# Attention of 32 images: score tiles of 32 queries by 4 heads, and probabilities transposed in 32x32 blocks on VectorE

## What was changed

A score tile now holds 32 queries of 4 heads in its 128 rows, so 273 tokens, padded to 288, make 9 blocks by 2 head groups, 18 tiles, two to each of nine turns, with no tile for odd queries. ScalarE scales both tiles of a turn. VectorE then turns both in one instruction, in 32x32 blocks: a block of 128 partitions by 32 keys becomes 32 keys of 4 heads by 32 queries, so it is multiplied with values repeated for four heads. TensorE's transposes, ScalarE's copies out of PSUM and GpSimd's and TensorE's work on the odd keys are gone. The partner features of the rotation are no longer projected a second time: the features are reordered so that partners stand 64 partitions apart, and a DMA swaps the halves of the sine product. All stages are given to other turns; the loop over images has a longer head and tail. The expert stage's code is the same.

```diff
-FULL = N // 128
-RT = N - FULL * 128
-NU = NH + 1
+KB = 32
+NB = -(-N // KB)
+NPAD = NB * KB
+HR = 128 // KB
+NG = NH // HR
+NU = NG * NB // 2
...
 # TensorE
-            def probs_T(i, u):
...
-                        last = tr(PS[:, TB, at:at + 128], E[:, (u - 1) % EB, t, keys], idn[:])
...
             def scores(i, par, u):
...
+                    g, block = divmod(2 * u + t, NB)
...
+                    last = mm(PS[:, 2 * ((par + u) % 2) + t, 0:N],
+                              qs[:, g, block].rearrange("p a n -> p (a n)"), kT[:, par, 0:N],
+                              start=True, stop=True)
...
+            def weighted(i, par, n):
+                if n == 0:
+                    pe.wait_ge(S["probsT"], NU * i + NU // 2 + 1)
+                    pe.wait_ge(S["vp"], 3 * i + 3)
...
+                for m in (2 * n, 2 * n + 1):
+                    if m == NB:
+                        pe.wait_ge(S["probsT"], NU * i + NU)
+                    last = mm(PS[:, ACC, 0:N], VP[:, par, m // NB, m % NB, :], TA[:, par, m // NB, m % NB, 0:N],
+                              start=(m == 0), stop=(m == 2 * NB - 1))
...
+            def queries(b):
...
+                mm(PS[:, MA, 0:NPAD], wqkv[:, 0:D], xnT[:, :, 0, :], start=True, stop=True).then_inc(S["q_ps"], 1)
+            def keys(b):
...
+                mm(PS[:, MC, 0:NPAD], wqkv[:, D:2 * D], xnT[:, :, 0, :], start=True, stop=True).then_inc(S["k_ps"], 1)
+            def vproj(b, r):
...
+                for n in range(3):
+                    last = mm(PS[:, MC, n * D:(n + 1) * D], xnT[:, 3 * r + n].rearrange("p a n -> p (a n)"),
+                              wqkv[:, 2 * D:3 * D], start=True, stop=True)
...
 # SyncE
+            def swap(j, n):
+                sp.wait_ge(S["sin_k" if n else "sin_q"], j + 1)
+                for h in range(2):
+                    to, of = slice(h * D // 2, (h + 1) * D // 2), slice((1 - h) * D // 2, (2 - h) * D // 2)
+                    sp.dma_start(swapped[to, n, :], rsn[of, n, :]).then_inc(S["swap_k" if n else "swap_q"], 16)
...
 # ScalarE
             def scaled(i, u):
                 act.wait_ge(S["recip"], NU * i + u + 1)
+                for t in range(2):
+                    rows = E[:, u % EB, t, 0:N]
+                    last = nc.scalar.activation(rows, rows, ACT.Copy, scale=rsum[:, u, t:t + 1])
+                last.then_inc(S["probs"], 1)
-            def probsT(i, u):
...
-                    nc.scalar.copy(AT[:, u - 1, :, 0:MQ], PS[:, TB, :].rearrange("p (c q) -> p c q", c=FULL)
-                                   ).then_inc(S["probsT_sb"], 1)
...
 # VectorE
-            def head_probs(i, u):
...
+            def turn(i, par, u):
+                dve.wait_ge(S["probs"], NU * i + u + 1)
...
+                    to = TA[:, par, g, :, t * KB:(t + 2) * KB].rearrange("p b (t n) -> p t b n", t=2)
+                v.transpose(to, E[:, u % EB]).then_inc(S["probsT"], 1)
...
             def step(i, par):      # VectorE's list
                 for u in range(NU):
+                    j, before = done_before(i, u, 1)
+                    if here(j):
+                        row_sums(j, before)
+                    if here(i):
+                        row_max(i, par, u)
+                    j, before = done_before(i, u, 2)
+                    if here(j):
+                        turn(j, par if u >= 2 else 1 - par, before)
+                    if u == 0 and here(i - 3):
+                        top(i - 3)
+                        experts(i - 3)
+                    if u == 1 and here(i - 2):
+                        residual(i - 2, par)
+                    if u == 2 and here(i + 1):
+                        rope_mul(i + 1, 0)
+                    if u == 2 and here(i):
+                        values(i, par, 2)
+                    if u == 3 and here(i - 3):
+                        places(i - 3)
+                    if u in (3, 5) and below(i, 1) and i == 0:
+                        first_weights(u // 4)
...
+                    if u == 4 and here(i + 1):
+                        rope_mul(i + 1, 1)
+                    if u == 6 and here(i + 1):
+                        values(i + 1, 1 - par, 0)
+                    if u == 7 and here(i + 2):
+                        token_stats(i + 2, par)
+                    if u == 8 and here(i + 2):
+                        normed(i + 2, par)
+                    if u == 8 and here(i + 1):
+                        values(i + 1, 1 - par, 1)
+                    if u == 8 and here(i - 2):
+                        logits(i - 2)
...
 # the loop over images
+                for i in range(-2, 6):
+                    step(i, i % 2)
+                with eng.Fori(6, B - 5, 2) as i:
+                    step(i, 0)
+                    step(i + 1, 1)
+                for i in range(B - 4, B + 3):
+                    step(i, i % 2)
```

More of the change, by code:

```diff
@@ L127, in early_fusion_kernel @@
         trb = sb("trb", [R, 2, R], bf16)
-        stage = sb("stage", [128, 2, 2048])
+        half = NG * NB * NPAD
+        turned = sb("turned", [128, 2 * half])
+        TA = turned[:].rearrange("p (u g b n) -> p u g b n", u=2, g=NG, b=NB)
+        stage = turned[:, half:half + NE * FH].rearrange("p (a n) -> p a n", a=2)
         arena = sb("arena", [128, HP * IMG])
         xt = arena[:, 0:2 * QP * NPATCH].rearrange("p (u q n) -> p u q n", u=2, q=QP)
-        H0 = sb("H0", [R, NT, D])
+        H0 = sb("H0", [R, 2, NT, D])
         HB = sb("HB", [R, 2, NT, D])
@@ L139, in early_fusion_kernel @@
         xn = sb("xn", [R, NT, D])
[L140 to L151, removed]
+        xnT = sb("xnT", [D, NB, HR, KB])
+        rc = sb("rc", [D, 2, NPAD])
+        rsn = sb("rsn", [D, 2, NPAD])
+        swapped = sb("swapped", [D, 2, NPAD])
+        qT = sb("qT", [D, NPAD])
+        kT = sb("kT", [D, 2, NPAD])
+        qs = sb("qs", [D, NG, NB, HR, KB])
+        VP = sb("VP", [128, 2, NG, NB, D])
         nmax = sb("nmax", [128, NU, 2])
@@ L200, in early_fusion_kernel @@
         adr = sb("adr", [1, 3, NE])
-        cmp_, cda = (AT[0:1, 2 * i:2 * i + 2].rearrange("p h c n -> p (h c n)")[:, 0:TILES * NE].rearrange(
-            "p (n e) -> p n e", e=NE) for i in range(2))
+        cmp_, cda = (turned[0:1, i * TILES * NE:(i + 1) * TILES * NE].rearrange("p (n e) -> p n e", e=NE)
+                     for i in range(2))
         tio = sb("tio", [1, 2, TILES])
@@ L223, in parts @@
             return [flat[:, i * size:(i + 1) * size].rearrange("p (t d) -> p t d", t=NT) for i in range(count)]
-        flat = dict(a=stage[0:R].rearrange("p a n -> p (a n)"), b=AT[0:R].rearrange("p h c n -> p (h c n)"),
-                    c=VP[0:R].rearrange("p u h c d -> p (u h c d)"))
+        flat = dict(a=turned[0:R, half:2 * half], b=turned[0:R], c=vflat[0:R])
         res = parts(flat["a"], UE // 2, 2 * w) + parts(flat["b"], UE // 2, 2 * w)
@@ L256, in below, with here, done_before, steps @@
             return isinstance(b, int) and b < n
[L258 to L295, removed]
+        def here(i):
+            return not isinstance(i, int) or 0 <= i < B
+        def done_before(i, u, lag):
+            return (i, u - lag) if u >= lag else (i - 1, u - lag + NU)
+        def steps(step):
+            def run(eng):
+                for i in range(-2, 6):
[5 more added lines that the diff above has]
+                    step(i, i % 2)
+            return run
         def slots(eng, total, stages, by_expert=(), ring=UP):
@@ L348, in load, with load_txt, step @@
                 sp.dma_start(xt[:, p], x[b]).then_inc(S[f"x{p}"], 16)
-            def load_txt(b):
-                if below(b, 1):
+            def load_txt(b, par):
+                if below(b, 2):
                     sp.wait_ge(S["setup_gpsimd"], 1)
                 else:
-                    sp.wait_ge(S["xn"], b)
-                    sp.wait_ge(S["hb"], b)
-                sp.dma_start(H0[0:TXT, 2, :], txt[b]).then_inc(S["txt_loaded"], 16)
+                    sp.wait_ge(S["xn"], b - 1)
+                    sp.wait_ge(S["hb"], b - 1)
+                sp.dma_start(H0[0:TXT, par, 2, :], txt[b]).then_inc(S["txt_loaded"], 16)
             load(0, 0)
-            load_txt(0)
-            sp.dma_start(wqkv[:], w_qkvr).then_inc(S["qkv_weights"], 16)
+            sp.dma_start(wqkv[:], w_qkv).then_inc(S["qkv_weights"], 16)
             sp.dma_start(cosT[:], rope).then_inc(S["qkv_weights"], 16)
             load(1, 1)
[L363 to L374, removed]
+            def swap(j, n):
[3 more added lines that the diff above has]
+                    sp.dma_start(swapped[to, n, :], rsn[of, n, :]).then_inc(S["swap_k" if n else "swap_q"], 16)
+            def step(i, par):
+                if here(i - 2):
+                    sp.wait_ge(S["h1"], i - 1)
+                    sp.dma_start(h1_dram[i - 2], H1[:].rearrange("p t d -> p (t d)")).then_inc(S["kept_h"], 16)
+                if here(i + 1):
+                    swap(i + 1, 0)
+                if here(i + 2):
+                    load_txt(i + 2, par)
```

(220 more changed lines are left out.)

401 lines of the change are left out of this document (100 added, 301 removed).

## The program it belongs to

```python
h = concat([patches(x) @ w_tok.T + b_tok, txt], axis=1)              # 32 x 273 x 128
n = layernorm(h)
q, k, v = split(n @ w_qkv.T + b_qkv, 3);  q, k = rope2d(q), rope2d(k)   # 8 heads of 16
logits = einsum('bhid,bhjd->bhij', q, k) * scale
logits = einsum('bhij,gh->bgij', logits, w_pre)                      # heads mixed
attn = softmax(logits, axis=-1)
attn = einsum('bhij,gh->bgij', attn, w_post)                         # heads mixed again
h = h + einsum('bhij,bhjd->bhid', attn, v) @ w_out.T + b_out
h = h + ffn(layernorm(h))        # top 2 of 8 experts, gelu, hidden 512, then a layernorm
```

## The kernel as it stood

| what | value |
|---|---|
| time, median of 3 runs | 1421.75 us (1420.57 to 1422.17) |
| the profiled execution's own time | 1420.51 us |
| its span in the profile | 1418.4 us |
| TensorE (PE) matmuls, busy | 1295.6 us, 91% |
| TensorE weight loads (PEld), busy | 1078.6 us, 76% |
| VectorE (DVE), busy | 904.4 us, 64% |
| ScalarE (ACT), busy | 1026.0 us, 72% |
| GpSimd (POOL), busy | 852.1 us, 60% |

### Its profile

How to read it: one execution, slowest core, us unless ns; L and a number is a source line. 1 busy time by engine, 2 the same in 40 slices (tenths; PEclk the granted TensorE clock), 3 DMA queues, 4 the chain that set the end, 5 groups by cost and what they waited for, 6 DMA issues and landing times.

```text
span 1418.4 us, 34325 instructions
## 1 busy us (share of the span) xinstructions
PE 1295.6 (91%) x8234; PEld 1078.6 (76%) x8235; DVE 904.4 (64%) x3163; ACT 1026.0 (72%) x3008; POOL 852.1 (60%) x1873
## 2 busy tenths in 40 slices
PE   5899999999999999999999999999589999997774
PEld 4677787777788777788777778777589999996321
DVE  3766666776666776666776666775356666664665
ACT  2788887888887888887888887888145555553776
POOL 1126666556666556665556665566846666665676
PEclk9999999999999999999999999999689999998998
DMA  6001111111111011111111111100222222221664
GB/s 255 19 28 32 34 53 37 31 35 31 33 52 36 31 35 31 37 48 36 31 35 31 38 47 36 31 19 14 67 74 80 79 79 82 78 79 56 190 183 112
DMA packets 69187, 82.89 MB, mean 58 GB/s; under 512 B 11204, under 2 KB 59327, under 8 KB 68626
## 3 DMA queue, kind: packets, MB, share of 16 engines
q1 hardware_dynamic: 57264, 57.17, 13.7%
q0 software_dynamic: 11008, 19.06, 4.2%
q10 hardware_dynamic: 866, 6.12, 1.1%
HBM read 52.64 MB, written 30.64 MB: 59 GB/s over the span
## 4 chain that ended last, share of the span: by engine, by line
PE 54%; DVE 18%; POOL 9%; issue 9%; ACT 6%; DMA 1%; DVEq 1%; POOLq 0%; ACTq 0%; SPq 0%
PE PS L1263 10%; PE PS L1415 9%; PE PS L1225 8%; PE PS L1179 6%; PE PS L1243 4%; DVE bst L856 4%; DVE nmax L934 3%; PE PS L1402 3%; PE PS L1403 3%; PE PS L1404 3%; ACT E L686 2%; PE PS L1269 2%; POOL rs L452 2%; DVE xn L881 2%; POOL qT L475 2%
## 5 line engine op out<-in xcount | busy, mean ns | idle before, releaser
L1225 PE MATMUL PS<-kT,qs 128*128 128x273 f32 x1024 | 280.9, 397 | 1.8 <-ACT E L686 1.4
L1263 PE MATMUL PS<-AT,VP 128*128 128x273 f32 x1024 | 278.5, 394 | 0.0
L686 ACT ACTIVATE E<-PS,nmax 128x273 f32<-128x273 f32 x512 | 243.9, 484 | 25.8 <-DVE nmax L934 21.3
L934 DVE TENSOR_REDUCE nmax<-PS 128x2 f32<-128x546 f32 (+1 forms) x288 | 206.8, 718 | 72.2 <-PE PS L1225 72.2
L571 POOL DMA_INDIRECT dram_routed<-xr,slu x192 | 188.9, 984 | 60.6 <-issue 60.6
L1225 PEld LDWEIGHTS PS<-kT,qs 128*128 128x128 f32 x1024 | 184.2, 190 | 35.7 <-issue 2.9
L627 POOL DMA_INDIRECT dram_results<-arena,du x152 | 156.4, 1029 | 64.8 <-issue 64.2
L713 ACT COPY AT<-PS 128x512 f32<-128x512 f32 x256 | 150.2, 587 | 59.0 <-PE PS L1243 59.0
L1263 PEld LDWEIGHTS PS<-AT,VP 128*128 128x128 f32 x1024 | 175.3, 191 | 20.2
L1243 PEld LDWEIGHTS PS<-small,E 128*128 128x128 f32 x1024 | 125.9, 141 | 52.8 <-ACT ATR L720 22.2
L1243 PE MATMUL PS<-small,E 128*128 128x128 f32 x1024 | 156.2, 274 | 8.9 <-ACT ATR L720 8.7
(11 more groups left out here) (181 smaller groups left out, 2741.0 us busy)
## 6 DMA issues: line engine op xcount, KB each, us to landing
arena<-in_x SPq DMA_DIRECT2D x32, 588.0 KB, 3.7
arena<-dram_routed SPq DMA_DIRECT2D x76, 144.0 KB, 2.4
dram_h<-H SPq DMA_DIRECT2D x32, 147.0 KB
w1hl<-dram_h SPq DMA_DIRECT2D x32, 147.0 KB
stage<-dram_results SPq DMA_DIRECT2D x16, 196.0 KB
AT<-dram_results SPq DMA_DIRECT2D x16, 196.0 KB
out<-VP SPq DMA_DIRECT2D x32, 98.0 KB
dram_routed<-xr,slu POOLq DMA_INDIRECT x192, 2.3
```

Source lines behind the costliest of these rows:

```text
L686: nc.scalar.activation(bank, PS[0:rows, 2 * ((par + u) % 2) + t, 0:N], ACT.Exp, bias=nmax[0:rows, u, t:t + 1], accum_out=esum[0:rows, u, t ...
L934: v.tensor_reduce(nmax[0:rows, u], PS[0:rows, b0:b0 + 2, 0:N], AX.X, ALU.max, negate=True).then_inc(S["max"], 1)
L1225: last = mm(PS[0:rows, 2 * ((par + u) % 2) + t, 0:N], q, kT[:, par, 0:N], start=True, stop=True)
L1263: last = mm(acc, VP[:, par, g, c, :], AT[:, g, c, :], start=(g == 0 and c == 0), stop=False)
```

## Timing with the edit

Run time went up by 6.1%.

The changed kernel takes 1509.07 us (median of 4 runs, 1507.57 to 1510.64) against 1421.96 us of the kernel before in the same series. The ratio is 1.0613, with a 95% interval of 1.0595 to 1.0632: slower by about 87 us.

What follows compares the result with a forecast made beforehand. TensorE was taken to set the attention's pace; afterwards three engines level near 24 to 25 us, with hand-offs, give 27.5 to 28 us per image, 77 us less over 32 images, ends about even: 1345 us, range 1295 to 1400.

Steps and rivals of the forecast that it cites:

- Its busy time after the change: TensorE in the attention: from about 29 to 25 us per image, with probability transposes and half the rotated-feature products gone.
- A block transpose of 576 elements: VectorE in the attention: nine per image, 6.5 us together, estimated from the 546-element maximum at 718 ns.
- The strongest rival named: Block transpose with strided output costs twice the estimate; VectorE needs 30 us per image plus waits, kernel 1475 us; slower 0.12.
- 3.3 were summed: VectorE per image: gains 6.5 us of block transposes, loses 3.2 us of scalings, going from 20.4 to about 24 us.
- it was to stay: ScalarE per image: drops 4.7 us of copies, adds 4.2 us of half-tile scalings, stays near 25 us.
- three level engines: TensorE, VectorE and ScalarE in the attention come out level near 24 to 25 us per image; none can run full.
- 27.5 to 28 us per image: Attention time per image, with hand-offs within each of nine turns; some 2.4 us less than before, 77 us over 32 images.
- the ends were expected to come out even: One more pipeline step at the ends costs a few us; bias products leaving the tail give about as much.

## Looking back

### Why the prediction was wrong

The main cause of the slowdown is where ScalarE's query scalings were put, and not how much work any engine has. Of the nine turns of an image, turns 4 and 0 have scores that need the eighth and the fourth scaling of the queries, and those stand in ScalarE's list of the turn just before, behind its exponentials and tile scalings. TensorE stood 131 us in front of them over the kernel, and its granted clock in the attention fell from 1.00 to 0.93. With the same eight scalings per image given to earlier turns, and nothing else changed, the kernel took 1397.8 us in place of 1509.1, less than the 1422 us of the kernel before.

What the prediction had right, by the traces:

- TensorE was the busiest engine of the attention before, and loses work. Its busy time after the change was estimated at 25 us per image; in the kernel with the scalings early and the first value products late, where the clock is full, it is 681.8 us in 750 us at 27.2 us per image, 24.7 us.
- A block transpose of 576 elements was estimated at about 720 ns; it takes 769 ns. The strongest rival named, a transpose at twice the estimate, did not come. VectorE gained 2.7 us per image (87.6 / 32) where 3.3 were summed, ScalarE lost 0.9 us where it was to stay. The Trainium skill, "VectorE: DVE Perf Modes", section "The three transpose paths", says that this transpose turns 32x32 blocks only; the trace shows one instruction for a 128x576 tile pair and not its blocks, for which the changed kernel lays out the values, four heads of 32 keys. Its 311 ns are for another type and size, and no run here has them.

The step that failed is the one from three level engines, 24 to 25 us each, to "27.5 to 28 us per image": it allowed some 3 us per image for handing work from engine to engine, and 32.4 us were measured, some 7 above the 25 us of the busiest engine. It took for granted that the turns would keep their look-ahead: scores of the next turn made while the exponentials of this one run. It asked how much work falls into each turn and not, for each wait, at which place of another engine's list its releaser stands. In the kernel before, ScalarE scaled the queries of a head three turns ahead of its scores, which had 1.8 us of idle time in all. After the change the last scaling comes in the turn just before. Each such turn is then a serial chain: exponentials, two tile scalings, a query scaling, the scores, the maximum, the next exponentials; one took 5.41 us, where 32.4 us per image are 3.6 us for the mean of nine turns. Of the 88.2 us by which the span grew, 75.6 lie in the attention.

The second thing that the sum left out is the clock. Behind an idle stretch of 2.9 us the trace shows eight matmuls at 0.57 of full clock, and the scores took 2.18 us in place of 1.08. With useless matmuls in the wait, the clock of the stretch was 1.00 and the kernel took 1453.6 us, 55 us less, though the fillers kept TensorE busy for 108 of 800 us: the low clock costs about 55 us. What the late scores cost beside it shows in the 111 us that the earlier scalings gave, where the clock rose to 0.97 only. The Trainium skill, "TensorE: Matmul & The Clock Gate", Part 1, says that "the default state is throttled, and activity releases the throttle"; the trace agrees, with 1.00 where TensorE was kept busy and 0.57 behind the wait.

The forecast of 1345 us fits another kernel than the one built: with the scalings early and the first value products a turn later, which shortens a second wait of the same kind (2.0 to 1.0 us per image for ScalarE's copy out of the accumulator), the time is 1347.0 us and the image 27.2 us. That both figures agree so closely is in part luck, as an image under the forecast and ends over it (below) cancel. The range of 1295 to 1400 us gave the order of the lists no room, and the one way to slower that was named, with 0.12 for slower at all, was a costly block transpose.

A smaller term was mis-sized as well: the ends were expected to come out even, one more pipeline step against the bias products that leave the tail. The first exponential comes 3.8 us later and the tail is 8.4 us longer, 12 us in all. What lengthens the tail was not tried and stays open.

VectorE's longer list was the strongest rival for the cause. With half of each transpose left out, so that half the probabilities are stale, VectorE had 81 us less to do for its transposes and the kernel took 1479.1 us, 30 us less, some of it perhaps through the clock (0.96 in place of 0.93). If VectorE set the pace, all 81 us would have come off.

### What to carry to other kernels

When stages are given to new slots, go through the waits one by one and count how many slots lie between the place where the releaser stands in its engine's list and the place of the wait; work that nobody needs to be late, such as a scaling of inputs that have long been there, belongs well ahead of it. TensorE, with less work than before, still held up the others here, and its idle time cost clock as well as time: look at the granted clock behind each wait before a lighter engine is taken for a gain. And when a sum of busy times says faster while the run is slower, the first row to read is the idle time ahead of the first link of the chain, here the scores.

### What the runs showed of the hardware

TensorE's clock can fall to the lower of its two levels behind a wait of about 2 us: in the kernel with early scalings a wait of 2.08 us was followed by 4.2 us at 0.60 of full clock, while the same kernel held 1.00 ahead of it. The length of the wait alone did not decide it: of 28 such waits in 800 us, all of 1.9 to 2.1 us, 13 were followed by the lower clock and 15 by 1.00; in the changed kernel as it was built it was 20 of 25 waits of 2.85 to 3.25 us and one of 21 of 1.64 to 1.84 us. And work without use can pay: useless matmuls for 108.4 of 800 us of TensorE's time went with a kernel 55 us faster.
